# The bf16 split of the row maxima, moved from VectorE to GpSimd in an attention and FFN layer

### Which function is being tuned?

```python
def attention_fwd(x, wq, wk, wv, wo, n_heads=32):
    xq = rotary_pos_emb((x @ wq.T).reshape(B, T, n_heads, hd))
    xk = rotary_pos_emb((x @ wk.T).reshape(B, T, n_heads, hd))
    xv = (x @ wv.T).reshape(B, T, n_heads, hd)
    scores = jnp.einsum('bqhd,bkhd->bhqk', xq, xk) * hd ** (-0.5)
    scores = jnp.where(causal[None, None], scores, NEG_INF)
    probs = jax.nn.softmax(scores, axis=-1)
    return jnp.einsum('bhqk,bkhd->bqhd', probs, xv).reshape(B, T, C) @ wo.T

def ffn(x, w_gate, w_up, w_down):
    xf = x / 128.0
    inter = jax.nn.silu(einsum('bsh,ih->bsi', xf, w_gate)) * einsum('bsh,ih->bsi', xf, w_up)
    inter_q = jnp.trunc(jnp.clip(inter * 128.0, -128.0, 127.0)).astype(jnp.int8)
    down = einsum('bsi,hi->bsh', inter_q.astype(float32), w_down)
    return jnp.trunc(jnp.clip(down * 128.0, -128.0, 127.0)).astype(jnp.int8)

x = _layernorm(x + attention_fwd(x, wq, wk, wv, wo))
x = _layernorm(x + ffn(x, w_gate, w_up, w_down))
```

### What was edited?

`max_pieces` goes from VectorE's list to GpSimd's, where the pieces of octet k are made at the start of step 4k+4, ahead of that step's cut. VectorE made the negative of the extremes with two operations that multiply by -1; GpSimd uses a plain copy and a plain subtraction, and the sign goes into the keys' strips, whose fixed columns become -1. The second half of the low part of the output weights (`wo_lo(9)`) goes behind the first pieces, at step 4.

```diff
@@ gpsimd
+            def max_pieces(g):
+                pool.wait_ge(S["mx"], OCT * g + OCT)
+                pool.wait_ge(S["pads"], 3)
+                wait(pool, "mt_t", g - 1)
+                r, slot = g % 2, max_slots(g % 2)
+                nc.gpsimd.tensor_copy(slot[:, :, 0, :], nb[:, r, :, :]).then_inc(S["mp0"], 1)
+                pool.wait_ge(S["mp0"], g + 1)
+                nc.gpsimd.tensor_tensor(slot[:, :, 1, :], nb[:, r, :, :], slot[:, :, 0, :], ALU.subtract).then_inc(S["mp"], 1)
...
             third_piece(0, 1, 3)
             wo_lo(8)
-            wo_lo(9)
             for g in range(STEPS):
                 b, s = divmod(g, PAIRS)
+                if g % 4 == 0 and 0 < g <= NP:
+                    max_pieces(g // 4 - 1)
+                if g == 4:
+                    wo_lo(9)
                 if b > 1 and s == 2:
                     rstd(b - 2, 1)
                 if LAG_CUT <= g < NP + LAG_CUT:
@@ vector
-            def max_pieces(g):
-                dve.wait_ge(S["mx"], OCT * g + OCT)
-                dve.wait_ge(S["pads"], 3)
-                wait(dve, "mt_t", g - 1)
-                r, slot = g % 2, max_slots(g % 2)
-                nc.vector.tensor_scalar(slot[:, :, 0, :], nb[:, r, :, :], -1.0, None, ALU.mult).then_inc(S["mp0"], 1)
-                dve.wait_ge(S["mp0"], g + 1)
-                nc.vector.scalar_tensor_tensor(out=slot[:, :, 1, :], in0=nb[:, r, :, :], scalar=-1.0, in1=slot[:, :, 0, :],
-                                               op0=ALU.mult, op1=ALU.subtract).then_inc(S["mp"], 1)
...
             for h in range(OCT):
-                nc.vector.memset(own[:, :, :, h, SROWS + h:SROWS + h + OCT + 1:OCT], 1.0)
+                nc.vector.memset(own[:, :, :, h, SROWS + h:SROWS + h + OCT + 1:OCT], -1.0)
...
                 if g < NP:
                     maximum(g)
-                    if g % 4 == 3:
-                        max_pieces(g // 4)
```

### Where does the old version spend its time?

The page is one execution under the profiler, slowest core; times in us unless marked ns, Lnnn a source line. Parts: engine busy times, 40 slices in busy tenths (PEclk is TensorE's granted clock), DMA queues, the critical chain, the costliest instruction groups (busy, mean ns, idle before and its releaser), DMA issues.

```text
span 368.7 us, 6774 instructions
## 1 busy us (share of the span) xinstructions
PE 346.9 (94%) x2236; PEld 264.0 (72%) x2236; DVE 258.3 (70%) x896; ACT 201.8 (55%) x323; POOL 170.9 (46%) x210
## 2 busy tenths in 40 slices
PE   8998789999999979989999999999999999999992
PEld 5885456677776646766676688888888888878882
DVE  5847878777789986877547487766555556457876
ACT  5896476968758675775444624554354454221220
POOL 4478366765849474984555411270444322121011
PEclk9999699999999999999999999999999999999998
DMA  7959938596664948759300400122221101001111
GB/s 270 376 104 208 195 55 165 98 147 123 120 112 95 173 94 207 123 110 238 98 7 20 163 0 1 59 86 85 85 85 45 41 28 30 0 0 60 57 57 57
DMA packets 79983, 37.56 MB, mean 102 GB/s; under 512 B 68688, under 2 KB 73168, under 8 KB 79952
## 3 DMA queue, kind: packets, MB, share of 16 engines
q1 hardware_dynamic: 77072, 35.08, 41.0%
q10 hardware_dynamic: 2880, 2.10, 2.7%
HBM read 17.24 MB, written 2.10 MB: 52 GB/s over the span
## 4 chain that ended last, share of the span: by engine, by line
PE 76%; DVE 7%; POOL 6%; issue 4%; ACT 4%; DMA 2%; ACTq 1%; POOLq 0%; DVEq 0%
PE bank L964 8%; PE bank L965 7%; PE bank L966 7%; PE st_pair L965 5%; PE st_pair L964 5%; PE st_pair L966 5%; PE s_pair L964 5%; PE s_pair L965 5%; PE s_pair L966 5%; PE bank L1091 5%; DVE SM L753 3%; PE st_pair L1074 3%; PE bank L1202 3%; PE bank L1203 3%; DMA QT<-MT 2%
## 5 line engine op out<-in xcount | busy, mean ns | idle before, releaser
L753 DVE CUSTOM_DVE_ANT_0 SM<-s_pair,K 128x128 bf16<-128x128 f32 (+1 forms) x172 | 52.3, 351 | 21.9 <-PE s_pair L1059 21.6
L544 ACT ACTIVATE PTS<-st_pair 128x768 f32<-128x768 f32 x64 | 51.8, 809 | 26.3 <-PE st_pair L1075 25.3
L352 POOL TENSOR_TENSOR GL<-gu_raw,GH 128x1024 fp32r<-128x1024 f32 x11 | 27.0, 2451 | 54.2 <-ACT GH L584 54.2
L390 POOL TENSOR_SCALAR_AFFINE_SELECT PTS<-PTS 128x512 f32<-128x512 f32 x64 | 40.9, 645 | 10.2 <-ACT PTS L544 10.1
L675 ACT ACTIVATE f_a<-f_c 128x512 f32<-128x512 f32 x22 | 13.9, 632 | 55.8 <-DVE f_c L889 55.8
L753 DVE CUSTOM_DVE_ANT_0 SM<-bank,K 128x128 bf16<-128x128 f32 x84 | 26.4, 352 | 12.1 <-PE bank L1059 12.0
L372 POOL TENSOR_TENSOR RQ<-RQ,QS 128x256 f32<-128x256 f32 x32 | 22.9, 715 | 25.2 <-ACT QS L518 24.8
L1074 PE MATMUL st_pair<-QT 113*128 113x256 bf16 x128 | 28.3, 274 | 4.7 <-ACT PTS L544 4.4
L964 PE MATMUL st_pair<-YH,GH 128*128 128x512 f32 x80 | 31.2, 390 | 0.0
L965 PE MATMUL st_pair<-YL,GH 128*128 128x512 f32 x80 | 31.1, 389 | 0.0
L966 PE MATMUL st_pair<-YH,GL 128*128 128x512 f32 x80 | 31.1, 389 | 0.0
(11 more groups left out here) (154 smaller groups left out, 949.6 us busy)
## 6 DMA issues: line engine op xcount, KB each, us to landing
gu_raw<-wgu SPq DMA_DIRECT2D x11, 512.0 KB, 4.2
w_raw<-wqkvo SPq DMA_DIRECT2D x6, 512.0 KB, 9.0
wd_raw<-wd SPq DMA_DIRECT2D x11, 256.0 KB, 3.2
RES<-x SPq DMA_DIRECT2D x4, 512.0 KB, 5.0
out<-o SPq DMA_DIRECT2D x7, 256.0 KB, 2.0
XR<-xT SPq DMA_DIRECT2D x3, 512.0 KB, 6.6
w_raw<-wqkvo ACTq DMA_DIRECT2D x4, 256.0 KB, 4.2
QT<-QS SPq DMA_TRANSPOSE x64, 3.3
```

The costliest lines, as they stand in the source:

```text
L352: nc.gpsimd.tensor_tensor(GL[:, slot, :], gu_raw[:, raw, :], GH[:, slot, :].bitcast(F32), ALU.subtract).then_inc(S["gu_lo"], 1)
L390: nc.gpsimd.affine_select(own, own, [[0, 4], [1, P]], ALU.is_ge, zero, base=0, channel_multiplier=-1).then_inc(S["cut"], 1)
L544: nc.scalar.activation(PTS[:, r:r + 2, 0:SW], st_pair[:, :, 0:SW], ACT.Sigmoid, scale=-1.0).then_inc(S["pr"], 1)
L753: last = nc.vector.tensor_tensor_reduce(out=SM[:, (2 * p + half) % 3, cols], in0=bS[(2 * p + half) % 3][:, cols], in1=above, scale=1.0, sc ...
```

### What were the times without the change?

| what | value |
|---|---|
| time, median of 3 runs | 370.69 us (369.81 to 371.96) |
| the profiled execution, its own time | 370.38 us |
| its span | 368.7 us |
| PE busy | 346.9 us (94%) |
| DVE busy | 258.3 us (70%) |
| ACT busy | 201.8 us (55%) |
| POOL busy | 170.9 us (46%) |
| the chain that ended last | PE 76%, DVE 7%, POOL 6%, issue 4%, ACT 4%, DMA 2% |

### Faster or slower?

Faster: a run takes 0.82% less time than it did.

| | before | after |
|---|---|---|
| time, median (10 runs each) | 370.68 us | 368.15 us (367.43 to 370.42) |
| the profiled execution, its own time | 370.38 us | 368.99 us |
| its span | 368.7 us | 367.3 us |
| DVE busy | 258.3 us | 244.6 us |
| POOL busy | 170.9 us | 176.7 us |

The ratio of after to before is 0.9918, with a 95% interval of 0.9897 to 0.9939: the kernel became faster by 2.5 us at the medians. VectorE lost 13.7 us of busy time, GpSimd gained 5.8 us; neither number is the gain.

A forecast was written before the change was run, and what follows sets the result against it. Around 34 to 45 us the kernel was taken to be held by VectorE and, behind it, TensorE's clock. Sum: 370.7 - 4.1 (early gain) + 0.9 (GpSimd's give-back) - 0.3 (VectorE elsewhere) = 367.2 us, between 364.8 and 370.0.

The forecast's parts named there:

- The main cause: First octet, 34 to 45 us: GpSimd's streaming locks VectorE out, its splits take 1.00 and 2.29 us, TensorE idles 2.74 us.
- The early gain of 4.1 us: Around 34 to 45 us: of at most 5.6 us from TensorE's idle time and half clock, 4.1 was kept.
- The clock's share: TensorE from 39.2 to 45 us: half clock costs about 2.9 us, up to that much gained if it stays up.
- The 1.5 us: Part of the early 5.6 us not counted, for the third octet's transposes still landing and ScalarE pacing the steps behind.
- The give-back of 0.9 us: Behind GpSimd's long gate split ending at 149.6 us: GpSimd's added pieces cost two octets about 0.9 us in all.
- The 0.3 us returned by VectorE elsewhere: Other places where VectorE's pairs of splitting operations are on the chain: removing them gains about 0.3 us.
- The strongest way to the other side: Many octets' pieces late from GpSimd, 0.5 us at each of a dozen, early gain halved: about 374 us; slower 0.07.

### Why was the prediction right, and which of its steps missed?

**The outcome.** Forecast were 367.2 us (364.8 to 370.0); the kernel took 368.15 us against 370.68, ratio 0.9918 (0.9897 to 0.9939), and 0.9899 (0.9875 to 0.9922) when it was run again.

**The main cause.** The forecast said that the two small splitting operations of the first octet were long on VectorE (1.00 and 2.29 us for 128x16 elements) because GpSimd was streaming the low output weights at that time, and that the rotation and the maxima behind them had to wait. This holds. With nothing moved, and only one wait added so that GpSimd's second half starts behind the pieces, the second operation took 0.18 us and the kernel 367.32 us, ratio 0.9903 (0.9872 to 0.9934), all of the change's gain. With the first octet alone moved to GpSimd it took 366.44 us, ratio 0.9888 (0.9851 to 0.9926).

The Trainium skill has a rule for this in "SBUF — State Buffer", section "Who interferes with whom": VectorE's second port pair is shared with GpSimd and locked for a whole instruction, which hits two-port modes and, against a GpSimd operation that reads SBUF, VectorE operations with two SBUF inputs. The trace agrees: the operation with two inputs in SBUF took 2.29 us beside GpSimd's subtraction and ended with it, at 37.8 us, while a rotation with its main input in PSUM took 0.47 us beside such a subtraction. The other held operation has a single input, in SBUF, and ended with GpSimd's as well (35.33 against 35.30 us with the one wait added); for such an operation the rule asks for a two-port mode, and the trace doesn't show in which mode it ran.

**The early gain of 4.1 us.** The profiled execution of after was 3.2 us ahead of before at the third octet, 3.6 us if its later start of 0.35 us is taken off. The same kernel's second profile was 3.9 us ahead there. The size was nearly right.

**The clock's share was the mis-sized term.** The sum allowed up to 2.9 us for the half clock (1.2 GHz in place of 2.4) from 39 to 45 us. With VectorE still held and TensorE kept busy through its wait by six matmuls for nobody, the clock stayed full there, but only 1.4 to 1.6 us of lead was there at the second octet, as TensorE now waited 1.29 us for VectorE's next maxima, and none at the third, as it then waited 1.50 us for ScalarE's sigmoid and ran at half clock from 51.4 to 54.8 us; the whole kernel took 371.94 us, ratio 1.0027 (1.0007 to 1.0047). That second fall isn't the whole reason: three executions of it with a mean clock of 0.995 to 0.997, against 0.991 in the profiled one, took 369.08, 371.20 and 372.11 us. Why the full clock brings nothing there stays open. With one wait added for GpSimd, VectorE was free 2.2 us earlier and the second octet came 3.4 us earlier; the 1.2 us above VectorE's own share fit a clock share of nearly that size, and there it was kept: the third octet came 3.6 us earlier. So the estimate from these two runs is that the clock was worth 1.2 to 1.6 us at the second octet, not 2.9, and it stayed only where VectorE's delay was gone as well. No run separates the clock's share inside the change's own gain.

**What held back the rest.** The forecast kept 1.5 us back for the transposes of the third octet and for ScalarE. In after the waits there were 1.17 us for VectorE's maxima, 0.36 us for the copy of the first maxima, 0.76 us for the second octet's pieces and 1.13 us for ScalarE's sigmoid. So ScalarE was named rightly; the transposes aren't among them, and VectorE's next maxima weren't in the forecast. The 1.5 us are about what the clock's term was too large by (2.9 against 1.2 to 1.6 us), so it is in part luck that the early gain came out near 4.1 us.

**The give-back of 0.9 us was put in the wrong place.** It was expected behind the long gate split that ends near 149 us. There the pieces came in time. Instead TensorE waited for GpSimd's pieces at the second octet (0.76 us; in the kernel's second profile 0.38 us, and 0.86 us at the eleventh). The largest loss was one that the sum didn't have: the copy of the fifth octet's maxima lost its head start of 0.28 us, was issued together with a 512 KB load of x and took 6.5 us in place of 2.9; the lead fell from 3.0 to 1.0 us. This comes from GpSimd making the pieces and not from running 3 us earlier. With only the first octet moved, or only the wait added, the copy still went out first and the lead stayed at 3.7 us; with only octets 1 to 15 moved the kernel ran 3.1 us late and the copy met the load all the same (6.2 us). With that load issued later the copy took 2.5 us and the lead stayed at 2.4 us, but the kernel's 367.49 us, ratio 0.9896 (0.9862 to 0.9930), doesn't show at the median what it is worth.

**The 0.3 us returned by VectorE elsewhere** were not seen: with octets 1 to 15 back on VectorE the kernel was no slower.

**The strongest way to the other side** was that pieces from GpSimd come late, as its list runs a step behind TensorE. That mechanism is real. With octets 1 to 15 on GpSimd and the first octet left as before, the kernel took 374.01 us, ratio 1.0078 (1.0053 to 1.0103): TensorE waited 0.93 us for the second octet's pieces and ran at half clock from 52 to 56 us. In the full change it shows as three waits of 0.16 to 0.76 us (four of 0.17 to 0.86 us in its second profile) and as the copy that meets the load, and doesn't decide the sign; in the full change TensorE's clock stayed full from 39 to 60 us. What it costs in the whole is open: the kernel with the first octet alone has a ratio 0.1 to 0.3% lower than the change, less than the intervals are wide.

### What carries over to other kernels?

When a tiny VectorE operation shows a duration of microseconds, look at what GpSimd runs beside it and at when that ends: if the ends fall together, try to shift either one in time: one wait was worth as much here as moving the work. Ask of each part of a change whether it carries the gain: here one octet of sixteen did, and the other fifteen moved 11 us of VectorE's time that nobody waited for. When work goes to an engine that delivers it some tenths of a microsecond later, look at the transfers whose order this turns round: here a head start of 0.28 us was lost, and a copy took 6.5 us in place of 2.9.

### What did the runs show of the hardware?

- VectorE's split of 128x16 elements takes 0.17 to 0.18 us when free and 2.29 us beside a GpSimd subtraction of 128x1024; on GpSimd the two operations take 0.20 and 0.22 us, so for so small a tile GpSimd is hardly slower.
- A full clock won in one stretch need not be kept: in one profiled execution with the clock held up from 39 to 45 us, TensorE fell to 1.2 GHz at 51.4 us behind a wait of 1.50 us, where the kernel before, with a wait of the same 1.50 us there, had stayed at 2.4 GHz.
- A 64 KB copy took 6.5, 5.5 and 6.2 us in three profiles where it was issued within 0.02 us of a 512 KB load, 2.9 to 4.2 us in five where it was issued 0.28 to 0.38 us ahead of that load, and 2.5 us where the load went out 8 us later.
